# A product with a block-diagonal matrix, cut into two 64-row tiles of TensorE's array

## The chip, the cores and the metric

The kernel runs on one core of one Trainium2 chip. The core has five engines with queues of their own: TensorE (PE in the rows; PEld are its weight loads), VectorE (DVE), ScalarE (ACT), GpSimd (POOL) and SyncE (SP). Each engine runs its instructions in the order in which they are written, and semaphores tie the engines together. The metric is the time of one execution on the device in microseconds (us), lower is better.

## The reference

One layer of a network on an input of 16 batches x 256 nodes x 16 x 16 values. It has two halves. The first is a spatio-temporal graph convolution; the second sends each token to two of eight experts. The change lies in this part of the first half:

```
S = softmax over nodes of V_s @ sigmoid(prod2 + b_s)
for k in range(3):
    r = einsum('mn,bmn,bmft->bnft', cheb[k], S, x)
    out = out + einsum('bnft,fo->bnot', r, Theta[k])
sg = relu(out)
tc = conv along t of sg, 3 taps;   res = x projected by rw
y = relu(res + tc);   LayerNorm over t;   x = x + that
```

`Theta[k]` maps 16 features to 16 outputs and is the same for every time step t.

## The kernel before

A batch is held as two halves (h) of 128 partitions x 256 nodes. A partition of a half is a pair (t, f): 8 time steps x 16 features. Theta is brought to that layout as `thB`, a matrix of 128 rows x 3 x 128 columns (one block of 128 columns for each k). It is block-diagonal: a row (t, f) has values only in the 16 columns (t, o) of its own t, the rest is zero. So rows 0 to 63 (t 0 to 3 of the half) have values only in columns 0 to 63 of each k, and rows 64 to 127 only in columns 64 to 127.

The sums over features are taken first: `z = xn.T @ thB` for each 128 nodes (nt) and each half h (`z_part`, L379, matmul on L383), four products of 384 columns in a batch. ScalarE copies them from banks 2 and 3 to `z` in SBUF (`z_copy`, L597). Then `gconv` (L473) multiplies z with the masked attention matrix `am`.

All operands here are f32. An f32 product is executed as two passes, each with a weight load of its own, so one `pe.matmul` shows as two MATMULs and two LDWEIGHTS in the trace. A transpose is one pass.

The batches go through a software pipeline (`steps`, L234, a loop that is unrolled at both ends). In step f each engine does, in a written order, the logits, z and graph convolution of batch f, the front part of batch f+1 (`a`), the temporal convolution y and its LayerNorm of batch f-1 (`k`), and the routing of batch f-2 (`d`). TensorE's order in a step is:

- logits (L395); z of nt=0, h=0 (L383); the six products of y (L404 to L406); z of nt=0, h=1
- transposes of the softmaxed attention `prob` (L414), once VectorE has written it (L933)
- mean of y (L423), once ScalarE has evacuated y (L616); token transposes (L432)
- left and right factors of batch f+1 (L440), once ScalarE has normalised it (L573); router (L449)
- z of nt=1, both halves (L383); the product of the factors, whose stationary operand has 16 rows (L459); variance (L469)
- 11 products of `gconv` (L476), the transposes of the reciprocal deviations (L489, once VectorE has written them on L855), two small products (L500, L501), the twelfth of `gconv`

VectorE's order: softmax of batch f between the ends of older batches (L889, L891, L893, L916, L933), `am` (L953), weight splits (L908), a chain of small steps that inverts a square root (L851 to L855), and again L889, which waits for L489.
ScalarE's: exp (L610), z copy, y (L616), z copy, normalise (L573), copies for TensorE (L623 to L632), two z copies, tanh, weight copies.

After the pipeline the experts' part runs (from 400 us on); it is the longer part of the time and the change does not touch it.

Of the kernel before, what the change touches and what calls it, by code (L numbers as in the profile page):

```python
# [30 lines left out]
ACT = mybir.ActivationFunctionType  # L31
AX = mybir.AxisListType.X

P = 128
# [4 lines left out]
KC = 3  # L39
# [35 lines left out]
def metaformer_kernel(nc, xin, pack, wall, ebc, out):  # L75
    with ExitStack() as ctx:
# [3 lines left out]
        def sem(name):  # L80
            return ctx.enter_context(nc.semaphore(name))
# [12 lines left out]
        def const(name):  # L94
            at, n = PACK[name]
            return cst[:, at:at + n]
# [5 lines left out]
        def carve(n, dt=F32):  # L102

            at = used[0]
            used[0] += n
            assert used[0] <= WORK, used[0]
            v = work[:, at:at + n]
            return v if dt == F32 else v.bitcast(dt)

        bank = [ctx.enter_context(nc.psum_tensor(f"bank{i}", [P, 512], F32)) for i in range(8)]  # L110


        thB = carve(KC * P)
# [5 lines left out]
        xn = [carve(512).rearrange("p (h n) -> p h n", h=2) for _ in range(2)]  # L119
        stage = [carve(512), carve(512), cst[:, 0:512], carve(512)]  # L120
        z = carve(2 * KC * 2 * P).rearrange("p (n h k c) -> p n h k c", n=2, h=2, k=KC)
# [93 lines left out]
        s_z, s_zc = sem("z_mm"), sem("z")  # L215
# [29 lines left out]
        def batches(f):  # L245

            return [b if not isinstance(b, int) or 0 <= b < B else None for b in (f + 1, f, f - 1, f - 2)]
# [86 lines left out]
        def _(pe):  # L334
# [5 lines left out]
            for b in range(B):  # L340
                pe.wait_ge(s_xs[b % 4], b // 4 + 1)
                g, at = b // 8, 7 * T - T * (b % 8)
                for h in range(2):
                    xb = xn0[b % 4 if b % 4 < 3 else 3 + b // 4 % 2]
                    last = pe.matmul(bank[2][:, g * N:(g + 1) * N], u3w[:, h, at:at + P], xb[:, h, :],
                                     start=(b % 8 == 0 and h == 0), stop=(b % 8 == 7 and h == 1))
                last.then_inc(s_r1, 1)
            pe.wait_ge(s_dd, 1)
            for nt in range(2):
                for h in range(2):  # L350
                    last = pe.matmul(lhp[:, nt, :], u2[:, nt * P:(nt + 1) * P],
                                     dd[:, h].rearrange("p b t -> p (b t)"), start=(h == 0), stop=(h == 1))
# [3 lines left out]
            for nt in range(2):  # L356
                for g in range(2):
                    last = pe.transpose(bank[6][:, nt * N + g * P:nt * N + (g + 1) * P], r1t[:, g, nt * P:(nt + 1) * P], ident)
# [3 lines left out]
            for g in range(2):  # L362
                for nt in range(2):
                    last = pe.matmul(prp[:, g, :], r1[:, nt, 8 * g:8 * g + 8, :].rearrange("p b t -> p (b t)"),
                                     lh[:, nt, g * P:(g + 1) * P], start=(nt == 0), stop=(nt == 1))
# [4 lines left out]
                      start=True, stop=True).then_inc(s_et0, 1)  # L370
            for g in range(2):
                pe.wait_ge(s_etr, g + 1)
                for h in range(2):
                    last = pe.matmul(bank[6 + g][:, 136 * h:136 * h + 136],
                                     etr[:, g, h].rearrange("p t f -> p (t f)"), w1b, start=True, stop=True)
                last.then_inc(s_ee, 1)


            def z_part(f, q, nt, h):  # L379

                if nt == 1:
                    pe.wait_ge(s_zc, 4 * f + h + 1)
                pe.matmul(bank[2 + h][:, 0:KC * P], xn[q][:, h, nt * P:(nt + 1) * P], thB,  # L383
                          start=True, stop=True).then_inc(s_z, 1)

            def step(f, q):
                a, f, k, d = batches(f)
                p = 1 - q
                if f is not None:

                    pe.wait_ge(s_th, f + 1)
                    vs = const("vs").rearrange("p (j n) -> p j n", j=2)
                    for nt in range(2):
                        for jt in range(2):
                            last = pe.matmul(bank[1][:, nt * N:(nt + 1) * N], vs[:, jt, nt * P:(nt + 1) * P],  # L395
                                             sig[:, jt * N:(jt + 1) * N], start=(jt == 0), stop=(jt == 1))
                    last.then_inc(s_lg, 1)
                    z_part(f, q, 0, 0)
                if k is not None:

                    pe.wait_ge(s_sg, k + 1)
                    for h in range(2):
# [3 lines left out]
                        last = pe.matmul(yp, twA if h == 0 else twB, sg[:, 1 - h, :], start=False, stop=True)  # L406
                    last.then_inc(s_y, 1)
                if f is not None:
                    z_part(f, q, 0, 1)

                    pe.wait_ge(s_p, f + 1)
                    for mt in range(2):
                        for nt in range(2):
                            last = pe.transpose(bank[0][:, mt * N + nt * P:mt * N + (nt + 1) * P],  # L414
                                                prob[:, nt, mt * P:(mt + 1) * P], ident)
                    last.then_inc(s_st, 1)
                if k is not None:
# [4 lines left out]
                    for h in range(2):  # L422
                        last = pe.matmul(bank[6][:, 0:N], const("avg"), y[:, h, :], start=(h == 0), stop=(h == 1))  # L423
# [3 lines left out]
                if d is not None:  # L427

                    pe.wait_ge(s_tn, d + 1)
                    for c in range(2):  # L430
                        for h in range(2):
                            last = pe.transpose(bank[1][:, c * N + h * P:c * N + (h + 1) * P],  # L432
                                                rows[q][:, h, 0, c * P:(c + 1) * P], ident)
                    last.then_inc(s_tt, 1)
                if a is not None:
# [3 lines left out]
                    for h in range(2):  # L439
                        last = pe.matmul(bank[5][0:3 * T, 0:N], qqs[p][:, h].rearrange("p m t -> p (m t)"), xn[p][:, h, :],  # L440
                                         start=(h == 0), stop=(h == 1))
                    last.then_inc(s_lr, 1)
                if d is not None:
# [3 lines left out]
                    for h in range(2):  # L447
                        for c in range(2):
                            last = pe.matmul(bank[7][:, 2 * C + h * E:2 * C + (h + 1) * E], tnT[:, c, h * P:(h + 1) * P],  # L449
                                             rt[:, c, :], start=(c == 0), stop=(c == 1))  # L450
                    last.then_inc(s_rl, 1)
                if f is not None:
                    z_part(f, q, 1, 0)
                    z_part(f, q, 1, 1)
                if a is not None:

                    pe.wait_ge(s_lrc, a + 1)
                    for jt in range(2):
                        last = pe.matmul(bank[1][:, jt * N:(jt + 1) * N], lr[0:T, 1, jt * P:(jt + 1) * P], lr[0:T, 0, :],  # L459
                                         start=True, stop=True)  # L460
                    last.then_inc(s_pr, 1)
                if k is not None:
# [4 lines left out]
                    for nt in range(2):  # L467
                        for h in range(2):
                            last = pe.matmul(bank[7][:, nt * C:(nt + 1) * C], sq[:, h, nt * P:(nt + 1) * P],  # L469
                                             const("avgsel"), start=(h == 0), stop=(h == 1))  # L470
# [14 lines left out]
                if k is not None:  # L485

                    pe.wait_ge(s_rep, k + 1)
                    for nt in range(2):
                        last = pe.transpose(bank[6][:, N + nt * P:N + (nt + 1) * P], rep[:, nt].rearrange("p t o -> p (t o)"), ident)  # L489
                    last.then_inc(s_rt, 1)  # L490
                if d is not None:

                    pe.wait_ge(s_m, d + 1)
                    if beyond(d, B - 1):

                        for n, m in enumerate((mrun[:, 0, :], msum[:, 0, :], msum[:, 1, :])):
                            last = pe.matmul(bank[0][:, 0:E], onesB, m, start=(n == 0), stop=(n == 2))
# [4 lines left out]
                if f is not None:  # L502
                    gconv(1, range(2 * KC - 1, 2 * KC)).then_inc(s_out, 1)

            steps(pe.Fori, step)
            pe.wait_ge(s_tab, 1)
            pe.wait_ge(s_wlo, 4 * B)
# [58 lines left out]
        def _(act):  # L566
# [27 lines left out]
                act.wait_ge(s_wst[j], 16 * (f + 1))  # L594
                act.activation(whi_f[:, bass.ds((4 * f + j) * 512, 512)], stage[j], ACT.Copy).then_inc(s_whi, 1)

            def z_copy(f, nt, h):  # L597
                act.wait_ge(s_z, 4 * f + 2 * nt + h + 1)
                act.activation(z[:, nt, h].rearrange("p k c -> p (k c)"), bank[2 + h][:, 0:KC * P], ACT.Copy).then_inc(s_zc, 1)

            def step(f, q):
                a, f, k, d = batches(f)
# [4 lines left out]
                if f is not None:  # L607
                    act.wait_ge(s_nm, f + 1)
                    for nt in range(2):
                        last = act.activation(prob[:, nt, :], bank[1][:, nt * N:(nt + 1) * N], ACT.Exp,  # L610
                                              bias=negmx[:, nt:nt + 1], scale=0.5, accum_out=esum[:, nt:nt + 1])
                    last.then_inc(s_ex, 1)
                    z_copy(f, 0, 0)
# [3 lines left out]
                if f is not None:  # L617
                    z_copy(f, 0, 1)
# [14 lines left out]
                if f is not None:  # L633
                    z_copy(f, 1, 0)
                    z_copy(f, 1, 1)
# [576 lines left out]
```

## Time and profile before

| | |
|---|---|
| time, median of 3 runs (least to most) | 861.97 us (861.07 to 863.95) |
| the profiled execution | 865.13 us, its span 863.4 us |
| convolution steps | from 64 to about 360 us of the span |
| experts | from about 400 us to the end |
| TensorE busy | 767.6 us of the span |

The span is the time from the first to the last instruction of the profiled execution. A row of a timeline gives the start (us from the span's start), how long the row's instructions took together, engine, line and operation, what is written and read, the shape, the count, and in brackets how long the engine was idle before and what ended that. Matmuls are pipelined: a pass lasts longer than the distance to the next, so the rate is read from the distance of starts.

### The profile page before, as it was taken

How to read it: one execution, taken by the hardware profiler on the slowest of the kernel's cores; microseconds unless marked ns; L12 is line 12 of the kernel's file. 1: busy time of each engine (PE TensorE's matmuls, PEld its weight loads, DVE VectorE, ACT ScalarE, POOL GpSimd, SP SyncE). 2: the span in 40 equal slices, each digit the busy share in tenths (PEclk: the TensorE clock that was granted, in tenths of full speed). 3: DMA queues.
4: the chain of work that ended last, by engine and by line, in shares of the span. 5: the costliest groups of instructions: out<-in, count | busy, mean ns of one | idle time of the engine just before them, and what ended most of it. 6: DMA issues, size and time to landing. Idle time of an engine off the chain costs nothing.

```text
span 863.4 us, 20539 instructions
## 1 busy us (share of the span) xinstructions
PE 767.6 (89%) x5469; PEld 637.8 (74%) x5470; DVE 596.2 (69%) x1916; ACT 441.3 (51%) x1063; POOL 320.0 (37%) x320
## 2 busy tenths in 40 slices
PE   1869999999999999715999999999999999999991
PEld 1646777777777777514888888888888888888881
DVE  6933787888887888752666666766666666766663
ACT  2315565565555555314566655555556665555550
POOL 4300022233222223331345544455545554445543
PEclk9869999999999999956999999999999999999996
DMA  9000222323332233336232223322333222332322
GB/s 330 10 26 12 89 96 87 92 91 101 108 120 85 85 98 95 103 113 219 39 50 44 48 43 49 49 46 40 49 49 49 44 47 44 49 49 38 48 39 24
DMA packets 45499, 62.51 MB, mean 72 GB/s; under 512 B 4449, under 2 KB 34913, under 8 KB 45217
## 3 DMA queue, kind: packets, MB, share of 16 engines
q1 hardware_dynamic: 29984, 42.11, 16.3%
q0 software_dynamic: 14400, 19.02, 13.6%
q10 hardware_dynamic: 1088, 1.07, 0.4%
q8 instruction: 12, 0.20, 0.1%
q14 instruction: 15, 0.11, 0.0%
HBM read 36.58 MB, written 25.60 MB: 72 GB/s over the span
## 4 chain that ended last, share of the span: by engine, by line
PE 38%; issue 33%; POOL 10%; DMA 8%; DVE 7%; DVEq 1%; POOLq 1%; ACT 1%; SPq 0%; ACTq 0%
PE bank L558 19%; PE bank L541 16%; POOL xbuf L1113 7%; DMA o<-wlo_x,work 4%; DMA work<-xbuf 2%; PE bank L515 2%; DVE work L732 2%; POOL work L1155 1%; DMA wlo_x<-xin 1%; DVE work L708 1%; POOL work L1148 1%; DVE wlo_x L1070 1%; DMA xbuf<-work 1%; DVE work L1065 1%; POOL o L1159 1%
## 5 line engine op out<-in xcount | busy, mean ns | idle before, releaser
L676 ACT ACTIVATE work<-bank,cst 128x256 f32<-128x256 f32 x312 | 152.7, 489 | 182.8 <-PE bank L541 163.3
L558 PE MATMUL bank<-whi,work 128*128 x1248 | 206.7, 273 | 9.6 <-issue 8.0
L541 PE MATMUL bank<-wlo_x,whi 128*128 128x256 bf16 x1248 | 208.0, 274 | 0.0
L1159 POOL DMA_INDIRECT o<-wlo_x,work x78 | 133.5, 1711 | 113.7 <-DVE wlo_x L1070 98.5
L541 PE MATMUL bank<-wlo_x 128*128 128x256 bf16 x624 | 170.8, 274 | 0.0
L558 PE MATMUL bank<-wlo_x,work 128*128 x624 | 170.1, 273 | 0.0
L1041 DVE TENSOR_TENSOR work<-work 128x512 bf16<-128x512 f32 x156 | 105.1, 693 | 80.2 <-ACT work L677 80.2
L677 ACT ACTIVATE work<-bank,cst 128x256 bf16<-128x256 f32 x312 | 154.0, 494 | 0.0
L558 PEld LDWEIGHTS bank<-whi,work 128*128 128x128 bf16 x1248 | 119.2, 98 | 30.5 <-issue 17.1
L541 PEld LDWEIGHTS bank<-wlo_x,whi 128*128 x1248 | 122.7, 98 | 14.6
L1121 POOL TENSOR_TENSOR work<-work 128x2 f32<-128x2 f32 x16 | 12.0, 749 | 219.1 <-DVE work L899 219.1
L476 PE MATMUL bank<-work 128*128 128x256 f32 x384 | 90.5, 386 | 0.0
L1148 POOL TENSOR_TENSOR work<-work 128x512 f32<-128x512 f32 x39 | 49.4, 1266 | 108.9 <-DMA o<-wlo_x,work 90.3
L476 PEld LDWEIGHTS bank<-work 128*128 128x128 f32 x384 | 70.5, 190 | 8.6 <-issue 0.3
L1113 POOL DMA_INDIRECT xbuf<-work x64 | 63.6, 994 | 21.9 <-issue 17.3
L541 PEld LDWEIGHTS bank<-wlo_x 128*128 x624 | 61.3, 98 | 7.4
L558 PEld LDWEIGHTS bank<-wlo_x,work 128*128 128x128 bf16 x624 | 61.1, 98 | 7.1
L1053 DVE TENSOR_TENSOR work<-work,bank 128x256 f32<-128x256 f32 x78 | 32.8, 421 | 29.8 <-PE bank L558 28.0
L383 PE MATMUL bank<-work 128*128 128x384 f32 x128 | 50.5, 498 | 0.0
L1065 DVE SCALAR_TENSOR_TENSOR work<-work 128x256 f32<-128x256 f32 x78 | 34.3, 482 | 16.4 <-POOL work L1155 16.4
L1155 POOL TENSOR_TENSOR work<-work,mvh 128x2 f32<-128x2 f32 x39 | 34.8, 893 | 22.6 <-DVE work L1059 20.0
L515 PE MATMUL bank<-cst,work 128*128 128x128 f32 x156 | 25.1, 284 | 18.6 <-DMA work<-xbuf 17.1
(188 smaller groups left out, 1174.0 us busy)
## 6 DMA issues: line engine op xcount, KB each, us to landing
work<-wall SPq DMA_DIRECT2D x48, 256.0 KB, 3.2
work<-xbuf SPq DMA_DIRECT2D x39, 260.0 KB, 2.7
wlo_x<-xin SPq DMA_DIRECT2D x4, 1024.0 KB, 11.4
cst<-wall SPq DMA_DIRECT2D x16, 256.0 KB, 3.1
o<-wlo_x SPq DMA_DIRECT2D x16, 256.0 KB, 2.2
work<-ebc SPq DMA_DIRECT2D x1, 3072.0 KB, 12.3
cst<-pack SPq DMA_DIRECT2D x1, 2033.0 KB, 13.4
o<-wlo_x,work POOLq DMA_INDIRECT x78, 3.9
```

The source lines that it names most:

```text
L383: pe.matmul(bank[2 + h][:, 0:KC * P], xn[q][:, h, nt * P:(nt + 1) * P], thB, start=True, stop=True).then_inc(s_z, 1)
L476: last = pe.matmul(bank[4][:, h * N:(h + 1) * N], z[:, n % 2, h, n // 2, :], am[:, n // 2, n % 2, :], start=(n == 0), stop=(n == 2 * KC - 1))
L541: last = pe.matmul(hp, wt[:, col:col + P], xt[q][:, d, :], start=(n == 0), stop=(n == 5))
L558: last = pe.matmul(bank[6 + a][:, 0:N], ht[p][:, c, a * P:(a + 1) * P], wt[:, col:col + N], start=(n == 0), stop=(n == 3 * FC - 1))
L676: act.activation(hf[j % 2][:, c % 2, :], hp, ACT.Gelu, bias=b)
L677: last = act.activation(hhi[q][:, c, :], hp, ACT.Gelu, bias=b)
L1041: tt(hlo[q][:, 2 * j:2 * j + 2, :], hf[j % 2], hhi[q][:, 2 * j:2 * j + 2, :], ALU.subtract).then_inc(s_lo, 1)
L1065: stt(r[:, a, :], r[:, a, :], mrs[:, a:a + 1], be, ALU.mult, ALU.add)
L1113: pool.indirect_dma_start(out=xbuf, out_offset=bass.IndirectOffsetOnAxis(idx[p][:, h, s:s + 1].bitcast(U32), 0), in_=rows[p][:, h, s, :], ...
L1148: pool.tensor_tensor(r0[q], xrow[q][:, :, 0:N], gbb[:, 2, bass.ds(e, 1), :].broadcast_to([P, 2, N]), ALU.add)
L1155: pool.tensor_tensor(mrs, mvv, mvh, ALU.pow).then_inc(s_mpw, 1)
L1159: pool.indirect_dma_start(out=out, out_offset=bass.IndirectOffsetOnAxis(gi[1 - q][:, a, 1:2].bitcast(U32), 0), in_=yo[:, a, :], in_offset= ...
```

## The change

Each product of z is written as two products of 64 rows. Tile r=0 takes rows 0 to 63 of `xn` as stationary operand and columns 0 to 63 of each k of `thB` (192 columns in all), tile r=1 takes rows 64 to 127 and columns 64 to 127. The zero blocks are left out. The results of the two tiles go to two banks: bank 2 has r=0 of both halves h, bank 3 has r=1 of both. `z_copy` then copies a bank, and so 64 columns of each of the six blocks (h, k), in place of one half. The number of copies, their 384 elements per partition and the semaphores' counts stay.

So `z_part` issues both halves h in one call: four products of 192 columns at each of the two places in a step. In nt=0 that place is ahead of the products of y; the call that stood behind them is gone.

```diff
--- before.py
+++ after.py
@@ -376,12 +376,19 @@
                 last.then_inc(s_ee, 1)
 
 
-            def z_part(f, q, nt, h):
-
-                if nt == 1:
-                    pe.wait_ge(s_zc, 4 * f + h + 1)
-                pe.matmul(bank[2 + h][:, 0:KC * P], xn[q][:, h, nt * P:(nt + 1) * P], thB,
-                          start=True, stop=True).then_inc(s_z, 1)
+            thq = thB.rearrange("p (k r c) -> p k r c", k=KC, r=2)
+
+            def z_part(f, q, nt):
+
+                for h in range(2):
+                    for r in range(2):
+                        if nt == 1 and h == 0:
+                            pe.wait_ge(s_zc, 4 * f + r + 1)
+                        zp = bank[2 + r][:, h * KC * 64:(h + 1) * KC * 64].rearrange("p (k c) -> p k c", k=KC)
+                        last = pe.matmul(zp, xn[q][64 * r:64 * r + 64, h, nt * P:(nt + 1) * P],
+                                         thq[64 * r:64 * r + 64, :, r, :], start=True, stop=True)
+                        if h == 1:
+                            last.then_inc(s_z, 1)
 
             def step(f, q):
                 a, f, k, d = batches(f)
@@ -395,7 +402,7 @@
                             last = pe.matmul(bank[1][:, nt * N:(nt + 1) * N], vs[:, jt, nt * P:(nt + 1) * P],
                                              sig[:, jt * N:(jt + 1) * N], start=(jt == 0), stop=(jt == 1))
                     last.then_inc(s_lg, 1)
-                    z_part(f, q, 0, 0)
+                    z_part(f, q, 0)
                 if k is not None:
 
                     pe.wait_ge(s_sg, k + 1)
@@ -406,8 +413,6 @@
                         last = pe.matmul(yp, twA if h == 0 else twB, sg[:, 1 - h, :], start=False, stop=True)
                     last.then_inc(s_y, 1)
                 if f is not None:
-                    z_part(f, q, 0, 1)
-
                     pe.wait_ge(s_p, f + 1)
                     for mt in range(2):
                         for nt in range(2):
@@ -450,8 +455,7 @@
                                              rt[:, c, :], start=(c == 0), stop=(c == 1))
                     last.then_inc(s_rl, 1)
                 if f is not None:
-                    z_part(f, q, 1, 0)
-                    z_part(f, q, 1, 1)
+                    z_part(f, q, 1)
                 if a is not None:
 
                     pe.wait_ge(s_lrc, a + 1)
@@ -594,9 +598,10 @@
                 act.wait_ge(s_wst[j], 16 * (f + 1))
                 act.activation(whi_f[:, bass.ds((4 * f + j) * 512, 512)], stage[j], ACT.Copy).then_inc(s_whi, 1)
 
-            def z_copy(f, nt, h):
-                act.wait_ge(s_z, 4 * f + 2 * nt + h + 1)
-                act.activation(z[:, nt, h].rearrange("p k c -> p (k c)"), bank[2 + h][:, 0:KC * P], ACT.Copy).then_inc(s_zc, 1)
+            def z_copy(f, nt, r):
+                act.wait_ge(s_z, 4 * f + 2 * nt + r + 1)
+                zr = z[:, nt].rearrange("p h k c -> p (h k) c")[:, :, 64 * r:64 * r + 64]
+                act.activation(zr, bank[2 + r][:, 0:KC * P].rearrange("p (g c) -> p g c", c=64), ACT.Copy).then_inc(s_zc, 1)
 
             def step(f, q):
                 a, f, k, d = batches(f)
```

In the order of TensorE's instructions the first place is the stretch between the logits and the mean of y. The waits name semaphores: gconv is ScalarE's relu of the graph convolution, prob is VectorE's softmax (L933), y is ScalarE's evacuation of y (L616), x1 is VectorE's L891. Before:

```order
L395 MATMUL bank<-work,cst 128x256 x3
L383 MATMUL bank<-work 128x384
L404 MATMUL bank<-work 128x256 [waits gconv]
L405 MATMUL bank<-work 128x256
L406 MATMUL bank<-work 128x256
L404 MATMUL bank<-work 128x256
L405 MATMUL bank<-work 128x256
L406 MATMUL bank<-work 128x256
L383 MATMUL bank<-work 128x384
L414 MATMUL bank<-cst,work 128x128 [waits prob]
L414 MATMUL bank<-cst,work 128x128 x3
L423 MATMUL bank<-work,cst 128x256 [waits x1,y]
```

Now, with L388 the products of z, L411 to L413 those of y, L419 the transposes and L428 the mean:

```order
L402 MATMUL bank<-work,cst 128x256 x3
L388 MATMUL bank<-work 128x192 x4
L411 MATMUL bank<-work 128x256 [waits gconv]
L412 MATMUL bank<-work 128x256
L413 MATMUL bank<-work 128x256
L411 MATMUL bank<-work 128x256
L412 MATMUL bank<-work 128x256
L413 MATMUL bank<-work 128x256
L419 MATMUL bank<-cst,work 128x128 [waits prob]
L419 MATMUL bank<-cst,work 128x128 x3
L428 MATMUL bank<-work,cst 128x256 [waits x1,y]
```

One product of z stood ahead of y and one behind it; now all of nt=0 stands ahead, and between y and the mean only the transposes are left.

The second place on TensorE is from the router's products to the variance; z is ScalarE's copy, lr its copy of the factors, router_logits VectorE's copy, square ScalarE's L632. Before:

```order
L449 MATMUL bank<-cst,work 128x8 x3
L383 MATMUL bank<-work 128x384 [waits z] x2
L459 MATMUL bank<-work 128x256 [waits lr]
L459 MATMUL bank<-work 128x256
L469 MATMUL bank<-cst,work 128x16 [waits router_logits,square]
```

Now (L454 the router, L463 the factors, L473 the variance):

```order
L454 MATMUL bank<-cst,work 128x8 x3
L388 MATMUL bank<-work 128x192 [waits z] x2
L388 MATMUL bank<-work 128x192 x2
L463 MATMUL bank<-work 128x256 [waits lr]
L463 MATMUL bank<-work 128x256
L473 MATMUL bank<-cst,work 128x16 [waits router_logits,square]
```

Two products of 384 columns have become four of 192, at the same place and behind the same waits.

## Rows read from the trace of the kernel before

**Rows 1.** The page: the span; TensorE's granted clock in 40 slices, in tenths.

```profile
span 863.4 us, 20539 instructions
...
PEclk9869999999999999956999999999999999999996
```

**Rows 2.** Windows: stretch, length, busy of PE, PEld, DVE, ACT, POOL; clock; DMA.

```profile
64.00:340.00 276.00, 273.94 (x1334) 211.14 (x1333) 214.76 (x870) 154.42 (x337) 60.04 (x75) 1.00 0.29 89
```

**Rows 3.** Waits, 64 to 340 us: who for whom, us in total, times, longest.

```profile
DVE work L889 <- PE bank L489: 9.8, 14, 1.5
PEld bank L414 <- DVE work L933: 9.4, 13, 2.1
PEld bank L459 <- issue: 8.2, 15, 0.5
```

**Rows 4.** Timeline of PE in one step, from its first product of z.

```profile
208.20 0.81 PE L383 MATMUL bank<-work 128*128 128x384 f32 x2
208.85 0.59 PE L404 MATMUL bank<-work 128*128 128x256 f32 x2
209.28 0.59 PE L405 MATMUL bank<-work 128*128 128x256 f32 x2
...
211.01 0.59 PE L406 MATMUL bank<-work 128*128 128x256 f32 x2
...
212.24 0.66 PE L414 MATMUL bank<-cst,work 128*128 128x128 f32 x4
212.73 1.03 PE L423 MATMUL bank<-work,cst 128*128 128x256 f32 x4
```

**Rows 5.** Timeline of PEld, the weight loads, same step.

```profile
212.24 0.42 PEld L414 LDWEIGHTS bank<-cst,work 128*128 128x128 f32 x4 [0.61 <-DVE work L933]
212.63 0.73 PEld L423 LDWEIGHTS bank<-work,cst 128*128 128x128 f32 x4
...
214.13 0.60 PEld L440 LDWEIGHTS bank<-work 128*48 128x48 f32 x4 [0.17 <-issue]
215.12 0.97 PEld L449 LDWEIGHTS bank<-cst,work 128*128 128x128 f32 x8 [0.40 <-ACT work L623]
216.01 0.95 PEld L383 LDWEIGHTS bank<-work 128*128 128x128 f32 x4
217.50 0.72 PEld L459 LDWEIGHTS bank<-work 16*128 16x128 f32 x4 [0.55 <-issue]
218.56 0.97 PEld L469 LDWEIGHTS bank<-cst,work 128*128 128x128 f32 x8 [0.33 <-issue]
```

**Rows 6.** Timelines of single passes and loads there, by narrow windows.

```profile
217.09 0.49 PE L383 MATMUL bank<-work 128*128 128x384 f32 x1
...
217.61 0.18 PEld L459 LDWEIGHTS bank<-work 16*128 16x128 f32 x1
...
217.83 0.18 PEld L459 LDWEIGHTS bank<-work 16*128 16x128 f32 x1
```

**Rows 7.** Timeline of ACT in that step: y, and the normalisation of the next batch.

```profile
211.64 0.69 ACT L616 ACTIVATE work<-bank,work 128x512 f32<-128x512 f32 x1
...
212.67 1.08 ACT L573 ACTIVATE work<-wlo_x,work 128x256 f32 x2
```

**Rows 8.** Timeline of DVE in that step: both ends of its two chains.

```profile
206.11 0.87 DVE L889 SCALAR_TENSOR_TENSOR work<-work,cst,bank 128x256 f32<-128x256 f32 x2 [0.67 <-PE bank L489]
...
211.55 0.64 DVE L933 TENSOR_SCALAR work<-work 128x256 f32<-128x256 f32 x2
...
219.67 0.19 DVE L851 TENSOR_SCALAR work<-bank 128x32 f32<-128x32 f32 x1 [0.30 <-PE bank L469]
...
223.78 0.29 DVE L855 COPY work<-work 128x256 f32<-128x256 f32 x1
```

**Rows 9.** Timeline of PE in the third step (batch 2).

```profile
99.15 0.59 PE L406 MATMUL bank<-work 128*128 128x256 f32 x2
...
100.67 1.03 PE L423 MATMUL bank<-work,cst 128*128 128x256 f32 x4
```

## The prediction

> **What bounds the kernel now.** The windows come first. From 64 to 340 us, where the steps with z lie, TensorE is busy for 273.94 of 276 us, at a granted clock of 1.00, its 2.4 GHz level [rows 2]. A shorter product therefore looks like time gained. The waits say where that holds and where it does not: TensorE's loads for L414 waited 13 times for VectorE's L933, and VectorE's L889 waited 14 times for TensorE's L489 [rows 3]. So a step is a ring through both engines, and the timeline of one step shows it. L889 starts at 206.11, when L489 lets it; VectorE then works up to the end of L933 at 212.19, and L414's load starts 0.05 later, at 212.24 [rows 5, 8]. TensorE goes from there to L469, for which L851 waits until 219.67; VectorE's chain ends with L855 at 224.07 [rows 8], L489 follows, and the ring is closed.
>
> The two places of z lie differently to this ring. z of nt=1 is on it, between L414 and L469. z of nt=0 is not: after y's last pair (211.01 + 0.43 = 211.44) and the second product of z (0.645) TensorE would be free at 212.08, and L414 comes at 212.24 [rows 4]. Time saved at nt=0 ends in the wait for L933.
>
> **Unit costs.** Two passes of 384 columns take 208.85 - 208.20 = 0.645, two of 256 take 0.43 [rows 4]: 0.00084 us a column both times, so a pass of 192 columns streams for 0.16. Eight loads behind each other take 216.01 - 215.12, so 0.11 each [rows 5].
>
> A tile of fewer rows is in the trace at L459 (16 rows). The last pass of L383 starts at 217.09 and streams 0.32, to 217.41, but L459's first load waits until 217.50: 0.09 for the change of tile, idle before it 15 times in the stretch [rows 3, 5, 6]. Then the load itself, 0.11, has no pass beside it. The way out is alike: 217.50 + 0.11 + 4 x 0.215 = 218.47, and L469's first load is at 218.56 [rows 5]. Inside, loads run beside passes: the second starts 0.11 after the first, the third 0.22 later, one pass [rows 6]. Loading 16 rows costs as much as 128.
>
> **The block of eight passes.** The change turns each place's four passes of 384 columns (4 x 0.322 = 1.29) into eight of 192 and eight loads. No row shows two tiles of different rows one behind the other, so the block is bounded from both sides. If no two passes stream together: 0.11 + 8 x 0.16 = 1.39. If neighbours of different halves do, only the two passes of one product stay behind each other, which leaves 5 of 8 in line: 0.11 + 5 x 0.16 = 0.91. In between: passes stream together, but the loads come at 0.11 each and a half holds one load ahead. Followed through, the seventh load ends at 0.77, its pass at 0.93, the eighth pass at 1.09. I take 1.09: the nearest rows (L449's, L459's loads) show every load at 0.11 behind the one before, and loads that run beside passes.
>
> That different halves stream together is my assumption. The Trainium skill ("TensorE: Matmul & The Clock Gate", Part 3) states that matmuls on different row groups run concurrently, starting about 4 ns apart. By that the 1.39 would be out and 0.91 or 1.09 left; no row here shows it.
>
> **nt=0.** Both products now stand ahead of y: change of tile 0.09, block 1.09, change back 0.09, y's first load 0.11 = 1.38 instead of the 0.645 of the one product that stood there. y ends 0.735 later. Before, L616 ended at 212.33 [rows 7] and L423's load began at 212.63 without waiting [rows 5]: 0.25 spare, after 0.05 for the signal. The product of z that covered this is gone. Now L616 ends at 213.065, L423's load starts at 213.115 and its passes at 213.225 instead of 212.73: **0.49 later**, a new wait on the ring, TensorE for ScalarE's L616. L414 is not moved; it still waits for L933.
>
> Behind L616 ScalarE has a z copy and the normalisation, which ends at 213.75 [rows 7], now 214.485; L440's load, at 214.13 before [rows 5], moves to 214.62 and so has 0.085 to spare. The copy now writes six pieces of 64 columns. No row has that form: between nothing and 0.2 more each (the way from its 0.49 to L616's 0.69 [rows 7]); beyond the 0.085 it would cost up to 0.12 a step, 1.8 us in all. I take nothing. A faster copy gains nothing, since nobody waits for it.
>
> **nt=1.** Before: from its first load to L459's 217.50 - 216.01 = 1.49 [rows 5]. Now 0.09 to change the tile, 1.09, and the change to L459's tile, 0.09 as before: 1.28 from 216.00. **0.22 saved**, and it passes on: L469 comes earlier, and VectorE's chain and gconv both begin there.
>
> **Sum.** A full step is 0.49 - 0.22 = 0.27 longer. L414 waits for L933 in 13 steps [rows 3], batches 3 to 15; 12 of them are full: 3.24. In batches 1 and 2 the spare is smaller: L616 ends 1.32 after y's last pair starts, with 0.16 for signal and load that is 100.63, and L423 starts at 100.67 [rows 9], 0.04 later. So 0.735 - 0.04 - 0.22 = 0.475 each, 0.95. Batch 15 has no L459 behind z and must pay the change back itself: +0.49. Batch 0 has no y: -0.22. Together +4.5 us. The profiled execution took 865.13 (span 863.4 [rows 1] and 1.7 around it), 3.2 above the median; the difference carries over: 861.97 + 4.5 = **866.4 us**, 0.5% slower. The clock should stay: waits of up to 2.1 us lie inside the stretch that shows 1.00 [rows 2, 3].
>
> **Rivals.**
> *Loads of the two halves run at the same time.* Block 0.91, 0.18 less at each place. Full step 0.31 - 0.40 = -0.09, x12 = -1.1; batches 1 and 2 +0.23, 15 +0.13, 0 -0.40. Sum -1.1: 860.9. For it: a load of 16 rows takes as long as one of 128, so rows are not what it spends time on. Against: every load in the trace queues.
>
> *The tiles don't stream together*, so the change halves nothing. Block 1.39: full step 0.79 + 0.08 = 0.87, x12 = 10.4; batches 1 and 2 2.15, 15 1.1, 0 0.08. Sum 13.7: 875.7. For it: passes of f32 always follow each other here at full distance. Against: they all use the same rows.
>
> *The change of tile costs nothing with 64 rows* (the faster side). Then L459's 0.09 belongs to its 16 rows. nt=0 takes 0.98, y is 0.335 later and L423 0.09; nt=1 saves 0.31. Full step -0.22, x12 = -2.6; batch 15 -0.2, 0 -0.31. Sum -3.2: 858.8. It decides for faster once both places together lose less than 0.3 to changes. For it: only one such tile is in the trace; against: that one pays going in and out. With loads side by side too, nt=1 saves 0.49 and y is late by less than its 0.25: 16 x 0.49 = 7.8, the most the change can give, 854.
>
> *A load waits for the running pass of its own rows.* In the block only the loads of the other half would be hidden: 1.685, 0.6 more. Full step 1.09 + 0.38 = 1.47, x12 = 17.6; batches 1 and 2 3.35, 15 1.7, 0 0.38. Sum 23: 885. Against it are L459's loads, which start beside passes of the same 16 rows [rows 6]. The Trainium skill (same page and part) states that loads overlap running matmuls only when the row groups differ. The trace disagrees with that rule, so this has a small chance.
>
> **How the numbers follow.** Chances: forecast 0.38, loads side by side 0.22, nothing streams together 0.18, no cost of change 0.10, loads behind own passes 0.06, rest 0.06. The forecast's own range is 864.5 to 868.5 (0.1 us a step either way, and the copy). 0.3%, 2.6 us, is about what can be told from no change. Slower by more: 0.34 + 0.18 + 0.06 + 0.02 = 0.60; within: 0.04 + 0.17 + 0.02 + 0.02 = 0.25; faster: 0.15. The range of 8 in 10 reaches from the faster side to just above the case without streaming, 858.5 to 877; it leaves out the loads behind own passes and most of the gains beyond 3 us.
>
> **What would show it.** In the profile after: L428 (the mean) waits for ScalarE's L621 (y) in nearly every step, and L419 still for VectorE's L938. From the first load of z at nt=1 to L463's first load about 1.2 us instead of 1.49. Loads of z 0.11 apart, and passes of the second half that start before those of the first have streamed 0.16. If passes are 0.16 apart throughout, nothing streams together; if the loads of both halves start together, the first rival holds; if the first load of z follows the pass before without 0.09, the third. The forecast is wrong if L428 doesn't wait, or if VectorE's chain no longer follows L473.

## The result, and the profile after

The changed kernel takes 874.48 us (median of 4 runs, 871.36 to 875.75) against 862.82 for the kernel before in the same runs: a ratio of 1.0132, 95% interval 1.0098 to 1.0165, so 1.3% slower. The profiled execution took 875.75, its span is 873.9, 10.5 more than in [rows 1].

The page after: the span, TensorE's busy time and the clock in 40 slices.

```profile
span 873.9 us, 20795 instructions
PE 773.2 (88%) x5597; PEld 645.9 (74%) x5598; DVE 594.3 (68%) x1916; ACT 439.1 (50%) x1063; POOL 320.1 (37%) x320
...
PEclk9969989989998999955999999999999999999996
```

Against [rows 1] the clock's row has an 8 in slices 6, 9 and 13, where it had 9s. The windows of the steps, 73 to 350 us (length, busy of PE, PEld, DVE, ACT, POOL, clock, DMA), show it as a mean. After:

```profile
73.00:350.00 277.00, 273.29 (x1425) 215.40 (x1423) 208.93 (x860) 148.19 (x325) 59.78 (x74) 0.94 0.29 89
```

Before, the same stretch:

```profile
73.00:350.00 277.00, 276.01 (x1359) 214.43 (x1359) 219.39 (x896) 155.54 (x339) 64.45 (x79) 1.00 0.31 94
```

TensorE is busy nearly all the time in both; what differs is the granted clock, 0.94 against 1.00. The Trainium skill ("Trainium Kernel Development and Optimization", Performance Expectations) calls matmul busy time a bad measure of how close a kernel is to its limit. These two rows agree: by busy time nothing happened.

Windows of after at the seven places where the clock is at its lower level, 1.2 GHz (two of them, and the sum row). Such a stretch inside the steps is called a fall here:

```profile
125.20:131.90 6.70, 6.70 (x20) 5.53 (x20) 3.91 (x26) 3.52 (x7) 0.00 (x0) 0.50 0.34 117
224.20:227.50 3.30, 3.30 (x9) 2.67 (x8) 2.54 (x20) 3.07 (x7) 0.00 (x0) 0.50 0.48 171
...
sum 29.90, PE 29.90 PEld 24.53 DVE 20.30 ACT 21.85 POOL 0.00; mean PE 4.27 PEld 3.50 DVE 2.90 ACT 3.12 POOL 0.00
```

About 30 us at half speed cost some 15 us. The timeline of PE up to the third fall shows what TensorE did ahead of it:

```profile
219.83 1.06 PE L454 MATMUL bank<-cst,work 128*128 128x8 f32 x8
220.82 0.92 PE L388 MATMUL bank<-work 64*128 64x192 f32 x8
221.67 1.12 PE L463 MATMUL bank<-work 16*128 16x256 f32 x4
222.72 1.06 PE L473 MATMUL bank<-cst,work 128*128 128x16 f32 x8
223.64 6.68 PE L480 MATMUL bank<-work 128*128 128x256 f32 x22
```

Router (8 columns), the tiles of nt=1, the product with 16 rows, the variance (16 columns): then gconv's 22 passes take 6.68. Before, the row of the same 22 passes was

```profile
219.48 5.00 PE L476 MATMUL bank<-work 128*128 128x256 f32 x22
```

All seven falls begin 0.3 to 1.4 us after the variance's first pass, none near y. The other steps run the same products without one; why one step has a fall and the next has none is not shown. A step without a fall, from its logits (L402) to the next:

```profile
230.94 1.89 PE L402 MATMUL bank<-work,cst 128*128 128x256 f32 x8
232.76 0.92 PE L388 MATMUL bank<-work 64*128 64x192 f32 x8
233.61 0.70 PE L411 MATMUL bank<-work 128*128 128x256 f32 x2
...
236.69 0.66 PE L419 MATMUL bank<-cst,work 128*128 128x128 f32 x4 [0.21 <-DVE work L938]
237.33 1.12 PE L428 MATMUL bank<-work,cst 128*128 128x256 f32 x4
...
239.82 1.06 PE L454 MATMUL bank<-cst,work 128*128 128x8 f32 x8
240.80 0.92 PE L388 MATMUL bank<-work 64*128 64x192 f32 x8
241.66 1.13 PE L463 MATMUL bank<-work 16*128 16x256 f32 x4
...
249.24 0.38 PE L402 MATMUL bank<-work,cst 128*128 128x256 f32 x1
```

Such a step takes 249.24 - 230.94 = 18.30; before it was 18.62 (L889 at 206.11 in [rows 8], and at 224.73 in the next step). From the router's first pass to L463's it is 241.66 - 239.82 = 1.84. Before, by the loads of [rows 5], it was 217.50 - 215.12 = 2.38: 0.54 saved at nt=1. At nt=0 L428's first load comes 0.64 behind L419's (236.68), where L423's came 0.39 behind L414's (212.63 and 212.24 in [rows 5]): 0.25 later. ScalarE's evacuation of y and that load:

```profile
236.51 0.69 ACT L621 ACTIVATE work<-bank,work 128x512 f32<-128x512 f32 x1 [0.39 <-PE bank L413]
...
237.32 0.30 PEld L428 LDWEIGHTS bank<-work,cst 128*128 128x128 f32 x2 [0.22 <-issue]
```

L621 ends at 237.20 and the load starts 0.12 later. In every second full step the load starts 0.05 after L621's end and is only 0.15 later than before. Before, it followed the transposes' loads without a pause, 0.3 after y's evacuation.

How the tiles run, by narrow windows on PE at the block's start, and the loads of the block and of y's first product:

```profile
232.45 0.38 PE L402 MATMUL bank<-work,cst 128*128 128x256 f32 x1
232.76 0.43 PE L388 MATMUL bank<-work 64*128 64x192 f32 x2
...
232.76 0.60 PE L388 MATMUL bank<-work 64*128 64x192 f32 x4
...
232.76 0.63 PEld L388 LDWEIGHTS bank<-work 64*128 64x128 f32 x8 [0.33 <-issue]
233.61 0.30 PEld L411 LDWEIGHTS bank<-work 128*128 128x128 f32 x2 [0.23 <-issue]
```

The first two rows are what runs at 232.77 to 232.78, the third what has started by 233.04: the passes come in pairs started 0.01 apart, and the later pairs follow each other about 0.16 apart. The loads start in pairs too: two have started by 232.78, four by 232.89. From the first load at 232.76 to y's first load at 233.61 are 0.85, which is 0.11 + 4 x 0.16 and the change of tile, 0.09.

So there are two effects. From the first logits to the last it is 286.5 us, against 275.9 before, 10.6 more; the spans differ by 10.5. By the starts of their logits the seven steps with a fall take 142.93 us together, 20.4 each. At 18.28 each, an estimate from the steps beside them, it would be 127.96: 15.0 lost. The rest is a gain of 4.4 us, as a step without a fall is 0.3 shorter.

### The profile page after: what moved, and what is told of

Its sections match the earlier page's. It is cut to its first block, busy times and chain, and to the rows that moved or that the text cites. A ratio compares the mean times of both kernels' runs of the same rounds, so it can differ in the third digit from the quotient of the medians.

```text
span 873.9 us, 20795 instructions
## 1 busy us (share of the span) xinstructions
PE 773.2 (88%) x5597; PEld 645.9 (74%) x5598; DVE 594.3 (68%) x1916; ACT 439.1 (50%) x1063; POOL 320.1 (37%) x320
## 4 chain that ended last, share of the span: by engine, by line
PE 43%; issue 33%; POOL 9%; DMA 6%; DVE 6%; POOLq 1%; DVEq 1%; ACT 0%; SPq 0%
PE bank L562 21%; PE bank L545 19%; POOL xbuf L1118 7%; DMA o<-wlo_x,work 3%; PE bank L519 2%; DVE work L737 2%; DMA work<-ebc 2%; DMA wlo_x<-xin 1%; DVE work L713 1%; POOL work L1160 1%; DMA work<-xbuf 1%; POOL o L1164 1%; DMA xbuf<-work 1%; POOL work L1153 0%; POOL work L1106 0%
## 5 line engine op out<-in xcount | busy, mean ns | idle before, releaser
L480 PE MATMUL bank<-work 128*128 128x256 f32 x384 | 104.0, 428 | 0.1
L480 PEld LDWEIGHTS bank<-work 128*128 128x128 f32 x384 | 80.3, 216 | 12.8 <-issue 0.4
L577 ACT ACTIVATE work<-wlo_x,work 128x256 f32 (+1 forms) x56 | 30.0, 594 | 20.7 <-DVE work L730 18.5
```

What stands on the lines that cost most here:

```text
L480: last = pe.matmul(bank[4][:, h * N:(h + 1) * N], z[:, n % 2, h, n // 2, :], am[:, n // 2, n % 2, :], start=(n == 0), stop=(n == 2 * KC - 1))
```

## The experiments

Theory A after the result: the clock falls because the products of nt=1, the densest work between the router and the variance, stream for half as long. Theory B: because of the pauses at nt=0 (changes of tile, the wait of the mean for y). Theory C: because half of the array's rows stand still or the tile is changed. In e1 and e2 ScalarE's copy of the place without tiles is the old one as well.

**e1: tiles at nt=1 only.**

```diff
-                    z_part(f, q, 0)
+                    z_full(f, q, 0, 0)      # as before: ahead of y
...
+                    z_full(f, q, 0, 1)      # as before: behind y
```

> Tiles at nt=1 only; nt=0 as in the kernel before, one product ahead of y and one behind. In the changed kernel a step without a fall of TensorE's clock takes 18.30 us (18.62 before), and the loss comes from 30.7 us at the 1.2 GHz level between 121 and 344 us. Theory A (the clock falls because nt=1's products, the densest work between the router and the variance, stream for half as long): the falls stay; the step without a fall is 0.5 shorter than before, so about -7 us from the steps and +10 to +15 from the falls: 865 to 871. Theory B (the clock falls because of the pauses at nt=0: changes of tile and the wait of the mean for y): no falls, about 855.

Measured: 868.53 us, ratio 1.0067 (1.0049 to 1.0084). Windows of the steps, and the logits of three steps in a row:

```profile
73.00:350.00 277.00, 276.01 (x1388) 219.81 (x1388) 215.06 (x880) 150.01 (x330) 63.42 (x78) 0.95 0.30 91
...
207.21 0.38 PE L409 MATMUL bank<-work,cst 128*128 128x256 f32 x1
...
226.98 0.38 PE L409 MATMUL bank<-work,cst 128*128 128x256 f32 x1
...
245.04 0.38 PE L409 MATMUL bank<-work,cst 128*128 128x256 f32 x1
```

The clock is at 0.95 with nt=0 untouched: theory B falls. A step with a fall is 19.77 long, one without 18.06, 0.56 less than before. The tiles of nt=1 are a gain until the clock takes it back.

**e2: tiles at nt=0 only.**

```diff
-                    z_part(f, q, 1)
+                    z_full(f, q, 1, 0)
+                    z_full(f, q, 1, 1)
```

> Tiles at nt=0 only, both products ahead of y as in the change; nt=1 as in the kernel before. Theory A: no falls of the clock from 121 to 344 us; the mean still waits for y, 0.15 a step: +2 us, 865. Theory B: the falls stay, with nothing gained at nt=1: 876 to 880.

Measured: 868.96 us, ratio 1.0061 (1.0043 to 1.0080). Windows, and two logits in a row:

```profile
73.00:350.00 277.00, 272.44 (x1398) 209.06 (x1397) 215.69 (x879) 152.43 (x334) 62.64 (x78) 1.00 0.29 90
...
209.88 0.38 PE L409 MATMUL bank<-work,cst 128*128 128x256 f32 x1
...
228.66 0.38 PE L409 MATMUL bank<-work,cst 128*128 128x256 f32 x1
```

No falls in the steps; a step takes 18.78 to 18.84, 0.2 more than before. This is the wait for y, about 2.5 us over the full steps. The first step, of batch 0, took 18.08 from logits to logits instead of 16.44, another 1.6, as the clock fell to its lower level once more in it (see e11 and e12). Theory A expected 865, the wait alone, and was too low; the start explains 1.6 of the 4, the rest is not placed.

**e3: no tiles; half of nt=1's columns left out.**

```diff
-                pe.matmul(bank[2 + h][:, 0:KC * P], ..., thB,
+                w = KC * P if nt == 0 else KC * P // 2
+                pe.matmul(bank[2 + h][:, 0:w], ..., thB[:, 0:w],
```

> The kernel before, with nt=1's products on all 128 rows but only the first 192 of 384 columns (the rest of z for nt=1 is left out). No tile, no change of tile, same order; the products of nt=1 stream for half as long. Theory A (time streamed): the clock falls as in the changed kernel; 0.65 saved a step, so -9 us and +10 to +15 from falls: 864 to 869. Theory C (the clock falls because half the array's rows stand still, or because of the change to a 64-row tile): no falls, 853.

Measured: 866.21 us, ratio 1.0036 (1.0025 to 1.0048). Windows, and the timeline of PE into one of its falls:

```profile
73.00:350.00 277.00, 276.01 (x1338) 219.94 (x1336) 215.45 (x882) 151.42 (x332) 63.79 (x79) 0.95 0.29 92
...
235.02 0.90 PE L384 MATMUL bank<-work 128*128 128x192 f32 x4
235.84 1.13 PE L460 MATMUL bank<-work 16*128 16x256 f32 x4
236.90 1.18 PE L470 MATMUL bank<-cst,work 128*128 128x16 f32 x8
237.91 4.42 PE L477 MATMUL bank<-work 128*128 128x256 f32 x12
```

All 128 rows work and no 64-row tile is there, yet the clock falls, and at the same place: gconv's first 12 passes take 4.42 (11 took 2.62 in the changed kernel's step without a fall). Theory C is out as the cause; it is enough that nt=1's products are shorter. Work left out made the kernel slower.

**e4: the order alone,** both full products of nt=0 ahead of y.

```diff
                     z_part(f, q, 0, 0)
+                    z_part(f, q, 0, 1)
...
-                    z_part(f, q, 0, 1)
```

> The kernel before with both products of nt=0 ahead of y, no tiles: the change's order alone. y ends 0.645 later; with 0.25 to spare and 0.11 for the load the mean starts 0.5 later in full steps: +6 to +8 us, 869 to 871, and the mean waits for ScalarE's y in nearly every step. Theory A: the clock stays at the 2.4 GHz level. Theory B (pauses before the mean make it fall): falls as in the changed kernel, 880 or more.

Measured: 869.68 us, ratio 1.0084 (1.0064 to 1.0105). Windows, and the timeline of PE at the wait and at two logits:

```profile
73.00:350.00 277.00, 273.86 (x1326) 210.04 (x1324) 214.33 (x877) 150.15 (x330) 62.45 (x77) 1.00 0.29 90
...
208.61 0.38 PE L395 MATMUL bank<-work,cst 128*128 128x256 f32 x1
...
214.38 0.66 PE L413 MATMUL bank<-cst,work 128*128 128x128 f32 x4
215.16 1.13 PE L422 MATMUL bank<-work,cst 128*128 128x256 f32 x4
...
227.62 0.38 PE L395 MATMUL bank<-work,cst 128*128 128x256 f32 x1
```

Nearly as expected: the mean (L422) comes 0.78 behind L413 instead of 0.49, a step takes 19.01, 0.4 more and not 0.5, and the clock stays at 1.00. The pause before the mean costs its own length and no clock. With full products it is twice as dear as with tiles.

**e5: the changed kernel with wider moving operands** in the router and the variance, to put streamed columns back where they cost no time. The added columns are not read. The lines show the variance; the router is changed alike, and the results lie further apart in bank 7.

```diff
-                        ... bank[7][:, nt * C:(nt + 1) * C], sq[...], const("avgsel"), ...
+                        ... bank[7][:, nt * 112:(nt + 1) * 112], sq[...], cst[:, at:at + 112], ...
```

> The changed kernel, with the moving operands of the router (8 columns) and of the variance (16 columns) widened to 112 columns of the neighbouring constants; the added results are not read. Their passes are bound by loads of 0.11 each, and 112 columns stream for 0.094, so no pass gets longer. Theory A (the clock falls because too few columns stream between the router and the variance once nt=1's products are halved): no falls between 73 and 350 us, steps of 18.30: about 858 to 860. If the falls come from the tiles themselves or from the wait for y, they stay: 874.

Measured: 864.82 us (860.86 to 868.99, 10 runs), ratio 0.9995 (0.9977 to 1.0013). Windows:

```profile
73.00:350.00 277.00, 272.30 (x1495) 214.30 (x1493) 221.49 (x910) 156.15 (x342) 64.47 (x79) 1.00 0.30 95
```

The falls are gone from the profiled execution, as theory A says, and the 1.3% with them: the mean clock of the ten executions is 0.953 to 0.959, that of the changed kernel's four 0.939 to 0.942. From the first logits to the last the profiled execution takes 272.9 us, 3.0 less than the kernel before, in steps of 18.32 to 18.39, a little over the 18.30 expected. But the median lies above the 858 to 860 expected and gains nothing on the kernel before (865.30 in these runs). The profiled execution (862.24) is one of the shorter ones; why the others take longer is not shown.

**e6: the kernel before with the same wider operands.**

> The kernel before with the same wider operands: the price of the widening alone. Its clock does not fall in the steps. Theory A and its rivals: no change, 863, steps of 18.62 (0.1 us a step more if a pass of 112 columns holds up the next).

Measured: 865.90 us, ratio 1.0005 (0.9994 to 1.0015), clock as before:

```profile
73.00:350.00 277.00, 275.92 (x1359) 214.00 (x1358) 221.06 (x902) 155.09 (x339) 64.52 (x79) 1.00 0.30 95
```

Here the widening is free; it helps only where the clock fell.

**e7: tiles at nt=1 only, with the wider operands** (e1 and e5's edits together).

> Tiles at nt=1 only (nt=0 as before, around y) with the wider operands. Theory A: no falls, no wait for y: steps of 18.07 instead of 18.62, 855 to 857, faster than both kernels. If the falls stay: 868 as without the widening.

Measured: 858.82 us, ratio 0.9924 (0.9908 to 0.9940): faster than both kernels. Windows, and two logits:

```profile
73.00:350.00 277.00, 274.95 (x1446) 218.73 (x1445) 224.57 (x924) 157.32 (x342) 64.50 (x79) 1.00 0.31 96
...
202.80 0.38 PE L410 MATMUL bank<-work,cst 128*128 128x256 f32 x1
...
220.97 0.38 PE L410 MATMUL bank<-work,cst 128*128 128x256 f32 x1
```

Steps of 18.17 and no falls, so theory A holds; the step is 0.1 longer than e1's without a fall (18.06), and the time 2 us over the expected. The same tiles gave 1.0067 in e1; 1.4% hang on columns that nobody reads.

**e8: e7 with the loops exchanged,** both products of rows 0 to 63 first.

```diff
-                for h in range(2):
-                    for r in range(2):
+                for r in range(2):
+                    for h in range(2):
```

> Tiles at nt=1 with the wider operands, and the loops of the four products exchanged: both products of rows 0 to 63 first, then both of rows 64 to 127. In the order of the change the passes start in pairs 0.01 apart and the block streams in 4 slots of 0.16 (0.85 from its first load to the next tile's). If TensorE pairs only neighbours in its queue, 7 of 8 passes now follow each other: block 0.5 longer, 859 + 7 = 866. If it looks further ahead for passes of other rows, block and time stay: 0.85 and 859.

Measured: 857.97 us, ratio 0.9939 (0.9917 to 0.9961), as e7. What has started by 211.07, and the loads of the block and after it:

```profile
211.05 0.44 PE L389 MATMUL bank<-work 64*128 64x192 f32 x2
...
211.04 0.63 PEld L389 LDWEIGHTS bank<-work 64*128 64x128 f32 x8
211.90 0.29 PEld L472 LDWEIGHTS bank<-work 16*128 16x128 f32 x2 [0.23 <-issue]
```

The block is 0.86 long and its passes still start in pairs, though the written order has four passes of the first rows ahead of the second rows'. In the trace's records the block's first two loads both carry the wait for ScalarE's z copy, which in the written order stands at the first and at the fifth pass, the first of each half of the rows. So a pass is not paired with its neighbour in the written order alone.

**e9: e5 once more,** for another execution.

> The changed kernel with the wider operands once more, for another profile: its ten runs lay between 860.9 and 869.0 with mean clocks from 0.959 down to 0.953, and the one profiled (862.2) shows no fall between 73 and 350 us. Theory D (the stretch of nt=0, with its tiles, changes of tile and the wait for y, lets the clock fall in some executions too): a slow execution shows falls right behind that stretch. If no falls are there, the spread comes from before 73 us or from the experts.

Measured: 862.17 us, clock 1.00 from 73 to 350 us like e5. An execution near the low end again; it does not tell what makes the high ones.

**e10: tiles at both places, nt=0 around y,** with the wider operands.

```diff
-                    z_part(f, q, 0)
+                    z_part(f, q, 0, (0,))     # ahead of y
...
+                    z_part(f, q, 0, (1,))     # behind y
```

ScalarE's order changes with it: both z copies of nt=0 stand behind the evacuation of y, the second behind the normalisation too.

> Tiles at both places with the wider operands, but nt=0 as in the kernel before: half h=0 ahead of y, h=1 behind it; ScalarE evacuates y before it copies z. The mean no longer waits for y. If the wait for y was all that the tiles at nt=0 cost: steps of 18.1 to 18.2, 858 to 860, as with tiles at nt=1 alone, since nt=0 is off the ring. If the less work at nt=0 lets the clock fall (theory D): 862 to 868 in some executions.

Measured: 860.00 us (857.38 to 863.75, 8 runs), ratio 0.9962 (0.9943 to 0.9980). Windows of the profiled execution (857.38):

```profile
73.00:350.00 277.00, 274.97 (x1507) 215.07 (x1506) 224.45 (x923) 156.60 (x343) 64.38 (x79) 1.00 0.31 95
```

Its full steps are 18.14 to 18.17 long like e7's: with both changes of order the tiles at nt=0 cost nothing in them, and bring nothing, since nt=0 is not on the ring. The whole is still slower than e7 against the kernel before (0.9924, 0.9908 to 0.9940); a part of that lies in the step of batch 0 (see e11 and e12).

**e11 and e12: e10 and e2 once more,** for other executions.

> Tiles at both places around y, wider operands, once more for another profile: eight executions lay between 857.4 and 863.8 at mean clocks from 0.958 down to 0.947, and the one profiled (857.4) shows no fall from 73 to 350 us. Theory D: an execution at a low mean clock shows falls near the products of nt=0, each 1.7 us long in time lost. Otherwise they lie before 73 us or after 350 us.

> Tiles at nt=0 only, once more for another profile: seven executions lay between 865.8 and 870.7 at clocks of 0.961 to 0.951, the one profiled at 869.0 with steps of 18.80 and no fall from 73 to 350 us. Theory D: an execution at a low mean clock shows falls behind the products of nt=0; otherwise they lie outside that stretch.

Measured: 860.04 at a mean clock of 0.953, and 867.07 at 0.956. Windows of the steps in e11, and e12's clock is at 1.00 there as well:

```profile
73.00:350.00 277.00, 274.98 (x1506) 215.09 (x1506) 223.93 (x918) 157.13 (x343) 64.43 (x79) 1.00 0.31 95
```

No fall there in either, so theory D (falls at nt=0 too) has no support from 73 us on. In the step of batch 0, ahead of these windows, it has. With tiles at nt=0 (e10) and without (e7):

```profile
65.50:72.00 6.50, 5.43 (x22) 3.19 (x23) 2.93 (x7) 3.47 (x10) 0.24 (x1) 0.74 0.00 0
...
65.50:72.00 6.50, 4.86 (x25) 2.74 (x24) 3.21 (x8) 4.38 (x12) 0.24 (x1) 1.00 0.00 0
```

In the profiles of all seven runs with tiles at nt=0 (the changed kernel, e2, e5, e9 to e12) the clock of this stretch is 0.70 to 0.75, in the seven without it is 1.00. In e10 TensorE waits 2.1 us for `prob` ahead of its lower level, in e7 1.4 at the same place; which of the differences lets the clock fall is not shown. The step of batch 0 takes 16.89 in e10 and 15.87 in e7, 1.0 us more. e11's span is 2.7 longer than e10's with the same full steps: 1.1 of it are there at the last logits, the rest comes behind them. The slowest executions (863.75 for e10, 868.99 for e5) left no trace; where they lose it stays open.

## Why the prediction was right or wrong

The time lies in the range, and slower was forecast, but that is luck: without the falls the kernel would have come out on the faster side, and the loss is one that the text ruled out. None of the signs under "What would show it" concerns the clock.

- **"The clock should stay": the step that failed.** It put the clock's cost at nothing; the falls in the steps cost 15.0 us, and the step of batch 0, forecast 0.22 shorter, was 0.3 longer with its clock at 0.74 from 65.5 to 72 us (1.00 before). The argument was that waits of up to 2.1 us lie in a stretch at 1.00 [rows 2, 3], and waits are indeed not what makes it fall in the full steps (e4). What the argument did not ask is what becomes of a stretch in which TensorE is busy all the time with passes that stream little: router, a 16-row product, variance. The 1.29 of dense streaming between them [rows 4, 5] was halved, and that is enough (e1, e3); columns put back without time undo it (e5, e7). What to ask was at hand in the order of the instructions and in [rows 5]: passes of 8 and 16 columns, with loads of 0.11 each.
- **The block: 1.09 forecast, 0.76 measured** (0.85 with the change of tile). Two steps were off. Loads of different halves run together, so by the prediction's own sign the rival with loads side by side holds, and not the forecast. And "the two passes of one product stay behind each other, which leaves 5 of 8 in line" was wrong too: 4 of 8, because the second half does not wait for the first half's second pass.
- **nt=0: y 0.735 later forecast.** With the measured block it is 0.09 + 0.85 + 0.11 - 0.645 = 0.40. The new wait on ScalarE's y was the right mechanism, at the right place, but L428's load moved by 0.25 or 0.15, step by step in turn, not by 0.49. e2 and e4 show such a wait alone: 0.2 a step with tiles, 0.4 with full products.
- **nt=1: 0.22 saved forecast, 0.54 measured,** and it passes on along the ring as said: e1's steps without a fall are 0.56 shorter.
- **Sum of a step: +0.27 forecast, -0.32 measured** without falls. Without falls the changed kernel would have been about 4 us faster than before, by the estimate above. The profiled executions of e5 and e9 come near: 3.0 us less from the first logits to the last. The median of e5's ten executions does not show it. The faster side was given 0.15.
- **The change of tile, 0.09 in and out, also with 64 rows:** as forecast; L402's last pass starts at 232.45 and streams 0.215, to 232.67, and the tiles' first load is at 232.76. The rival without it is out.
- **No streaming together** (875.7), which is nearest to the measured time, is plainly not what happened. A time that fits a rival is no proof of it.
- **Loads behind the passes of their own rows** (885): out, the block is far shorter than 1.69.
- **The copy in six pieces, taken as nothing:** right. L419 still waits for L938, as said.

## What to carry to other kernels

A saving on TensorE can be lost again through the clock: look which passes next to the shortened one stream few columns for the time that their weight loads take, and read the granted clock by windows just behind them, not the busy time. Where such a stretch lets the clock fall, wider moving operands in the load-bound passes can keep it up; here they cost nothing (e6) to 0.1 us a step (e7 against e1). Two row tiles ran fully side by side, but paid 0.09 and an exposed load of 0.11 at the change to and from 128 rows, and moving them together took the cover away from y's evacuation.

## What was not expected of the hardware

- With TensorE busy 273 of 277 us the clock still fell, seven times, to 1.2 GHz for 3.3 to 6.7 us and a little more at a time; nothing in the rows of busy time shows it. By what measure the chip decides is not shown here; only that 112 columns in place of 8 and 16 kept the higher level (e5, e7).
- f32 passes of two 64-row tiles start within 0.01 of each other. The Trainium skill ("TensorE: Matmul & The Clock Gate", Part 3) states about 4 ns for matmuls on different row groups; the trace agrees nearly: by its times 232.764 and 232.770, 6 ns.
- The Trainium skill (same page and part) also states that matmuls start in program order, without reordering. e8 disagrees: with four passes of rows 0 to 63 written ahead of those of rows 64 to 127, two passes start within 0.02 and the block takes 0.86, as in the other order. The records do not name the rows; that the second pass is one of the other rows is inferred from the block's length and from the wait that its load carries.
